# DLRM tower on one core: twelve tables looked up by one-hot products instead of ten, with the work of the lookup divided anew

## The edit

Two tables of 1,250 rows (1 and 4) are now looked up too, in ten chunks each, so that 12 tables with 100 chunks are looked up and 15 tables (four groups a tile instead of five) are gathered. ScalarE makes two one-hots of an eight-chunk table and three of a ten-chunk one, in place (distance and Relu in the same buffer), the Relu over two chunks at a time. TensorE multiplies the `high` and `low` of a chunk one behind the other. The one-hots lie in a ring of 20 chunks, `high` and `low` in rings of three tables. VectorE subtracts ahead of its compares. Two lookups are copied into `cols` at a time. Eleven groups are turned between the lookups instead of eight. The first table is loaded in two halves, and the weights are loaded after table 7. The orders of TensorE, VectorE and ScalarE after the lookups are new, and the last tile's layers use other PSUM places.

```diff
-CHUNKS = 8
-ONEHOT = [3, 6, 7, 8, 12, 13, 17, 18, 21, 24]
+ONEHOT = [3, 6, 7, 1, 8, 12, 13, 4, 17, 18, 21, 24]
+CHUNKS = [10 if f in (1, 4) else 8 for f in ONEHOT]
-    HOTS = 3
-    BY_DVE = 7
-    BY_ACT = CHUNKS - BY_DVE
+    WEIGHTS_AFTER = 7
+    MOST = max(CHUNKS)
+    HOTS = 20
+    HALF = CHUNKS[0] // 2
+    BY_ACT = [3 if n > 8 else 2 for n in CHUNKS]
+    BY_DVE = [n - a for n, a in zip(CHUNKS, BY_ACT)]
+    FIRST = [sum(CHUNKS[:i]) for i in range(NHOT + 1)]
...
-        WARM = 17
-        AFTER = [[], [0], [1], [2], [], [3], [4], [5], [], [6, 7]]
+        AFTER = [[0], [1], [2], [3], [4], [5], [6], [7], [8], [9], [10], []]
         def by_dve(t, g):
-            return (t, g) in ((2, 2), (2, 4), (3, 1), (3, 3), (3, 4))
+            return (t, g) in ((3, 1), (3, 3))
...
             def lookup(i):
-                if i >= 2:
-                    pe.wait_ge(lookup_kept, i - 1)
-                pe.wait_ge(high_made, i + 1)
-                for c in range(CHUNKS):
...
-                    nc.tensor.matmul(ps_lookup(i), high[:, i % 2, c, :], hot(i, c), start=(c == 0), stop=False)
-                pe.wait_ge(low_made, i + 1)
-                for c in range(CHUNKS):
-                    last = nc.tensor.matmul(ps_lookup(i), low[:, i % 2, c, :], hot(i, c), start=False,
-                                            stop=(c == CHUNKS - 1))
-                last.then_inc(looked_up, 1)
+                if i >= 4:
+                    pe.wait_ge(lookup_kept, 2 * (i // 2 - 1))
+                n = CHUNKS[i]
+                for c in range(n):
+                    if i == 0 and c % HALF == 0:
+                        pe.wait_ge(low_made, c // HALF + 1)
+                    elif c == 0:
+                        pe.wait_ge(low_made, i + 2)
+                    if c < BY_DVE[i]:
+                        pe.wait_ge(hot_made_dve, MADE_DVE[i] + c + 1)
                     else:
+                        pe.wait_ge(hot_made_act, MADE_ACT[i] + c - BY_DVE[i] + 1)
+                    chosen = hot(i, c)[:, 0, 0:BATCH]
+                    nc.tensor.matmul(ps_lookup(i), high[:, i % RING, c, :], chosen, start=(c == 0), stop=False)
+                    nc.tensor.matmul(ps_lookup(i), low[:, i % RING, c, :], chosen, start=False, stop=(c == n - 1)
+                                     ).then_inc(hot_used, 1)
...
             gram_products(0, 0, 16)
-            turn_group(1, 3)
-            turn_group(1, 4)
+            turn_group(2, 3)
             gram_products(0, 16, EACH)
-            gram_products(1, 0, 4)
-            turn_group(2, 0)
-            gram_products(1, 4, 12)
-            turn_group(2, 1)
-            gram_products(1, 12, 20)
+            gram_products(1, 0, 20)
             turn_feat(0)
...
-            turn_group(2, 2)
-            turn_group(2, 3)
+            gram_products(2, 0, 6)
             layer2(0, (0,))
-            turn_group(2, 4)
+            gram_products(2, 6, 10)
             layer2(0, (1,))
-            gram_products(2, 0, 4)
             turn_feat(1)
...
             layer1(2, (0,))
-            turn_group(3, 4)
+            gram_products(3, 0, 12)
             layer1(2, (1,))
-            gram_products(3, 0, 10)
+            gram_products(3, 12, 24)
             layer1(2, (2,))
-            gram_products(3, 10, 20)
+            gram_products(3, 24, EACH)
             layer1(2, (3,))
-            gram_products(3, 20, EACH)
             layer2(2, (0, 1))
...
-            make_hot(0)
-            split_low(0)
-            for i in range(NHOT):
-                if i + 1 < NHOT:
-                    make_hot(i + 1)
-                    split_low(i + 1)
+            split_low(0, 0, HALF, 1)
+            make_hot(0, 0, 2)
+            split_low(0, HALF, CHUNKS[0], 2)
+            make_hot(0, 2, BY_DVE[0])
+            for i in range(1, NHOT):
+                split_low(i, 0, CHUNKS[i], i + 2)
+                make_hot(i, 0, BY_DVE[i])
...
             def make_hot(i):
                 act.wait_ge(spread_in[i % RING], 16 * (i // RING + 1))
...
+                if FIRST[i + 1] > HOTS:
+                    act.wait_ge(hot_used, FIRST[i + 1] - HOTS)
+                for c in range(BY_DVE[i], CHUNKS[i]):
+                    nc.scalar.activation(hot(i, c)[:, 0, 0:WIDE], ids_of(i), ACT.Abs, bias=row_of(row_neg, i, c)
+                                         ).then_inc(away_made, 1)
+                for c, n in ((6, 2),) if CHUNKS[i] == 8 else ((7, 1), (8, 2)):
+                    act.wait_ge(away_made, MADE_ACT[i] + c + n - BY_DVE[i])
+                    nc.scalar.activation(hot(i, c, n)[:, :, 0:WIDE], hot(i, c, n)[:, :, 0:WIDE].bitcast(fp32), ACT.Relu,
+                                         bias=1.0, scale=-1.0).then_inc(hot_made_act, n)
+            def keep_lookups(i):
+                act.wait_ge(hot_used, FIRST[i + 2])
+                nc.scalar.copy(cols[:, :, NGATHER + i:NGATHER + i + 2],
+                               psG[i // 2 % 2][:, :, :].rearrange("p f b -> p b f")).then_inc(lookup_kept, 2)
```

More of the change, by code:

```diff
@@ L11 @@
 PAIRS = TABLES * (TABLES - 1) // 2
-CHUNKS = 8
-ONEHOT = [3, 6, 7, 8, 12, 13, 17, 18, 21, 24]
+ONEHOT = [3, 6, 7, 1, 8, 12, 13, 4, 17, 18, 21, 24]
+CHUNKS = [10 if f in (1, 4) else 8 for f in ONEHOT]
 GATHER = [f for f in range(TABLES) if f not in ONEHOT]
 SLOTS = GATHER + ONEHOT
+PARTS, PART, PITCH = 3, 171, 172
+WIDE = PARTS * PART
 def pair_rows():
@@ L39, in dlrm_tower @@
     TILES = BATCH // P
+    LAST = TILES - 1
     SLOT = 32
@@ L47, in dlrm_tower @@
     RING = 3
-    PARTS, PART, PITCH = 3, 171, 172
-    WIDE = PARTS * PART
-    HOTS = 3
-    BY_DVE = 7
-    BY_ACT = CHUNKS - BY_DVE
+    WEIGHTS_AFTER = 7
[5 more added lines that the diff above has]
+    FIRST = [sum(CHUNKS[:i]) for i in range(NHOT + 1)]
+    MADE_DVE = [sum(BY_DVE[:i]) for i in range(NHOT + 1)]
+    MADE_ACT = [sum(BY_ACT[:i]) for i in range(NHOT + 1)]
     ROW_TILES = 2
@@ L58, in dlrm_tower @@
     U1, U2 = H1 // P, H2 // P
+    SIZES = sorted(set(CHUNKS))
+    WARM = 14
     ctx = ExitStack()
@@ L73, in dlrm_tower @@
         spread = sb("spread", [P, RING, PARTS, PITCH], i32)
[L74 to L84, removed]
+        rowI = sb("rowI", [P, len(SIZES), MOST], i32)
+        row_no = sb("row_no", [P, len(SIZES), MOST])
+        row_neg = sb("row_neg", [P, len(SIZES), MOST])
+        small = sb("small", [P, RING, MOST, DIM])
+        high = sb("high", [P, RING, MOST, DIM], fp32r)
+        low = sb("low", [P, RING, MOST, DIM], fp32r)
+        hots = sb("hots", [P, HOTS, WIDE + 1], fp32r)
         cols = sb("cols", [P, BATCH, SLOT])
@@ L105, in dlrm_tower @@
         psH = ps("psH", [P, U1, P])
-        LAST = TILES - 1
         def gram_ps(t, g):
@@ L115, in feat_ps @@
         def feat_ps(t, c):
-            return psH[:, c, :] if t < LAST or c == 0 else psG[LAST % 2][:, c - 1, 0:P]
+            return psH[:, c, :] if t < LAST else psG[0][:, c, 0:P] if c < 2 else psG[1][:, 0, 0:P]
         def h1_ps(t, u):
-            return psH[:, u, :] if t < LAST else psT[u][:, 0, :] if u < 2 else psG[1 - LAST % 2][:, u - 2, 0:P]
+            return psH[:, u, :] if t < LAST or u == 3 else psT[u][:, 0, :] if u < 2 else psG[1][:, 1, 0:P]
         def h2_ps(t, u):
-            return psA[:, u * P:(u + 1) * P] if t < LAST or u == 0 else psH[:, 1, :]
+            return psA[:, u * P:(u + 1) * P] if t < LAST or u == 0 else psG[0][:, 0, 0:P]
         psY = psA[0:1, H2:H2 + P]
         def ps_lookup(i):
-            return psG[1][:, i % 2, :]
+            return psG[i // 2 % 2][:, i % 2, :]
         ids_in = sem("ids_in")
@@ L138, in dlrm_tower @@
         small_in = [sem(f"small_in{i}") for i in range(RING)]
+        half_in = sem("half_in")
         row_ids = sem("row_ids")
@@ L145, in dlrm_tower @@
         away_made = sem("away_made")
-        looked_up = sem("looked_up")
+        hot_used = sem("hot_used")
         lookup_kept = sem("lookup_kept")
@@ L168, in dlrm_tower, with hot, row_of @@
         block = ctx.enter_context(nc.Block())
-        def hot(i, c):
-            made = hot_dve[:, i % HOTS, c, :] if c < BY_DVE else hot_act[:, i % HOTS, c - BY_DVE, :]
-            return made[:, 0:BATCH]
+        def hot(i, c, n=1):
+            at = (FIRST[i] + c) % HOTS
+            return hots[:, at:at + n, :]
         def ids_of(i):
             return spread[:, i % RING, :, 0:PART]
-        WARM = 17
-        AFTER = [[], [0], [1], [2], [], [3], [4], [5], [], [6, 7]]
+        def row_of(rows_at, i, c):
+            return rows_at[:, SIZES.index(CHUNKS[i]), c:c + 1]
+        AFTER = [[0], [1], [2], [3], [4], [5], [6], [7], [8], [9], [10], []]
         def by_dve(t, g):
-            return (t, g) in ((2, 2), (2, 4), (3, 1), (3, 3), (3, 4))
+            return (t, g) in ((3, 1), (3, 3))
         def moved(dve, t, g):
@@ L193, in _, with load_ids @@
             sp.dma_start(idx[:, :, :], ids.rearrange("(t p) f -> p t f", p=P)).then_inc(ids_in, 16)
+            def load_ids(i):
```

(191 more changed lines are left out.)

## The computation

```python
e = jnp.stack([tbl_0[ids[:, 0]], ..., tbl_26[ids[:, 26]]], axis=1)      # 512 x 27 x 128
z = _L0_rec_ref(e, 27)               # einsum('bnd,bmd->bnm'), the 351 pairs i < j
h = jnp.concatenate([z, dense_ctx], axis=1)
h = jnp.maximum(h @ W_top1 + b_top1, 0.0)       # 367 -> 512
h = jnp.maximum(h @ W_top2 + b_top2, 0.0)       # 512 -> 256
y = h @ W_top3                                  # 256 -> 1
```

## The kernel as it stood

| | us |
|---|---|
| median of 3 runs | 119.44 (119.22 to 120.2) |
| the profiled execution's own time | 119.39 |
| its span in the trace | 117.6 |
| PE busy in the span | 99.9 |
| DVE busy | 72.1 |
| ACT busy | 50.7 |
| POOL busy | 71.9 |

### One profiled run, no edit

One profiled execution on the slowest core, in us unless ns is written; L12 is line 12 of the kernel. 1 busy time (PEld: TensorE's weight loads), 2 busy tenths in 40 slices (PEclk: granted clock), 3 DMA queues, 4 the chain that ended last, 5 costly groups with the idle time before them and its releaser, 6 DMA issues.

```text
span 117.6 us, 3379 instructions
## 1 busy us (share of the span) xinstructions
PE 99.9 (85%) x1474; PEld 75.1 (64%) x1474; DVE 72.1 (61%) x108; ACT 50.7 (43%) x80; POOL 71.9 (61%) x75
## 2 busy tenths in 40 slices
PE   5998979797978898989888834997999999968993
PEld 5983637374645464555536723876988898958790
DVE  5399999999999999999993000511621064105300
ACT  5186364487575566647530602410620144022341
POOL 2777787868787777777778777677677720000000
PEclk9999999999999999999999999769999999999999
DMA  2989999665748494822111112121122210000000
GB/s 41 203 325 365 344 247 288 252 214 202 207 157 208 151 221 154 245 95 66 43 46 45 50 45 72 50 60 57 50 60 57 50 45 0 6 6 6 0 0 1
DMA packets 7332, 13.92 MB, mean 118 GB/s; under 512 B 2789, under 2 KB 3301, under 8 KB 7318
## 3 DMA queue, kind: packets, MB, share of 16 engines
q1 hardware_dynamic: 5142, 9.26, 26.0%
q0 software_dynamic: 2176, 4.46, 14.0%
HBM read 13.71 MB, written 0.00 MB: 117 GB/s over the span
## 4 chain that ended last, share of the span: by engine, by line
DVE 47%; PE 36%; issue 9%; DMA 4%; ACT 2%; SPq 0%; DVEq 0%
DVE hot_dve L469 36%; PE psG L334 11%; DVE low L460 9%; PE psH L295 8%; PE psT L258 5%; PE psA L306 4%; DMA spread<-onehot_ids_dram 4%; PE psG L274 2%; PE psA L314 2%; PE psH L284 2%; PE psT L295 1%; PE psG L295 1%; DVE turned L436 1%; ACT cols L565 1%; ACT feat L519 1%
## 5 line engine op out<-in xcount | busy, mean ns | idle before, releaser
L241 POOL DMA_INDIRECT rows<-table_dram,idx x68 | 71.1, 1046 | 22.2 <-issue 20.4
L469 DVE TENSOR_SCALAR hot_dve<-spread,row_no 128x513 fp32r<-128x513 int32 x70 | 46.7, 742 | 1.8 <-DMA spread<-onehot_ids_dram 1.8
L271 PE MATMUL psG<-hot_dve,high 128*128 128x512 f32 x70 | 25.2, 444 | 3.8 <-DVE hot_dve L469 3.5
L274 PE MATMUL psG<-hot_dve,low 128*128 128x512 f32 x70 | 18.9, 410 | 4.0 <-DVE low L460 4.0
L271 PEld LDWEIGHTS psG<-hot_dve,high 128*128 128x128 f32 x70 | 12.6, 188 | 14.5 <-DVE hot_dve L469 12.9
L565 ACT COPY cols<-psG 128x512 f32<-128x512 f32 x10 | 11.0, 1100 | 22.2 <-PE psG L274 22.2
L436 DVE STREAM_TRANSPOSE turned<-psG 128x864 f32<-128x864 f32 x4 | 4.3, 1083 | 26.1 <-PE psG L334 26.1
L334 PE MATMUL psG<-cols 128*32 128x27 f32 x1024 | 14.3, 199 | 6.1 <-issue 5.6
L274 PEld LDWEIGHTS psG<-hot_dve,low 128*128 128x128 f32 x70 | 12.4, 188 | 10.6 <-DVE low L460 8.3
L334 PEld LDWEIGHTS psG<-cols 128*32 128x32 f32 x1024 | 11.8, 114 | 9.3 <-issue 7.9
L507 ACT COPY cols<-psT 128x512 f32<-128x512 f32 (+1 forms) x15 | 8.6, 586 | 12.0 <-PE psT L258 12.0
(11 more groups left out here) (43 smaller groups left out, 59.6 us busy)
## 6 DMA issues: line engine op xcount, KB each, us to landing
small<-smalls_dram SPq DMA_DIRECT2D x10, 512.0 KB, 5.3
spread<-onehot_ids_dram SPq DMA_DIRECT2D x10, 258.0 KB, 4.2
rows<-table_dram,idx POOLq DMA_INDIRECT x68, 3.1
w<-w_dram SPq DMA_DIRECT2D x2, 512.0 KB, 7.2
w<-w_dram SPq DMA_DIRECT2D x1, 222.0 KB
idx<-ids_dram SPq DMA_DIRECT2D x1, 54.0 KB, 2.2
feat<-dense_dram SPq DMA_DIRECT2D x1, 32.0 KB, 8.0
w<-b_dram SPq DMA_DIRECT2D x1, 2.0 KB
```

Of the source, the lines that this page charges most:

```text
L241: pool.indirect_dma_start(rows[:, t % ROW_TILES, s, :], None, tables[f], bass.IndirectOffsetOnAxis(ap=idx[:, t, f:f + 1], axis=0)).then_in ...
L271: nc.tensor.matmul(ps_lookup(i), high[:, i % 2, c, :], hot(i, c), start=(c == 0), stop=False)
L274: last = nc.tensor.matmul(ps_lookup(i), low[:, i % 2, c, :], hot(i, c), start=False, stop=(c == CHUNKS - 1))
L469: nc.vector.tensor_scalar(hot_dve[:, i % HOTS, c, 0:WIDE], ids_of(i), row_no[:, c:c + 1], None, ALU.is_equal).then_inc(hot_made_dve, 1)
```

## A guess before measuring

The prediction took VectorE to bound the lookups and TensorE the part behind them. From 119.4 us it added 5.5 for the lookups and took off 2.3 for transposes and 1.0 for stalls and tail: 121.6 us, range 117.0 to 125.0.

## On the chip

Run time went up by 7.4%.

The changed kernel takes 128.58 us (median of 4 runs, 127.63 to 129.56) against 119.33 us for the kernel before: 1.074 times as long, 95% interval 1.064 to 1.084. It is 9.2 us slower. Some executions of a kernel are slower than others (117.49 to 122.13 us in seven of the kernel before), most of them at a lower mean granted clock, so ratios are taken from the faster ones of each kernel, and mean clocks stand beside times that are less than 2% apart. The profiled execution took 128.22 us, with a span of 126.5 us (before: 117.6).

A forecast was written before the change was run, and what follows sets the result against it.

The forecast's parts named there:

- the direction: Whole kernel: predicted slower, 121.6 us after 119.4; chance 0.62 for slower, 0.14 within 1%, 0.24 for faster.
- VectorE sets the pace of the lookups: Lookup stage: waits go from compare to compare, 5.73 us a table, 57.3 us for ten; 62.8 us after the change.
- The stage ends 5.5 us later: End of the lookup stage: 74 compares and 100 subtracted chunks on VectorE cost 48.5 + 14.3 = 62.8 us, 5.5 us later.
- Twenty-one transposes fewer, and a shorter tail: Behind the lookups: 18 transposes instead of 39 give 2.3 us; 1 us more off for the stalls and shorter tail.
- The stalls in which nothing is waited for stay nearly whole: TensorE's small products behind the lookups: stalls of 5.6 us in four places stay nearly whole.
- The rival: Small products: stalls come from the old order and vanish, 5.6 us off, near 117 us; only faster overall given, 0.24.
- a shortage of instructions: Small products' densest stretch: what the stalls look like, so the new order, packing products closer, should leave them.
- The earlier end of the gathers gains nothing: Behind the lookups: gathers ending earlier save no time, since no wait there is for a gather.
- The sum: Whole kernel: 119.4 + 5.5 - 2.3 - 1.0 = 121.6 us, range 117.0 to 125.0.

## Looking back

### Why the direction was right and the size too small

The main cause of the slowdown is the two further tables: their 14 more compares and 20 more subtracted chunks fall on VectorE, the engine that sets the pace of the lookups. With the weights loaded behind the last table, the new way of looking up takes 125.65 us with twelve tables and 110.98 us with ten, 14.7 us apart. VectorE's work in the lookups is 63.04 us in the one and 51.09 in the other; 14 x 0.656 + 20 x 1.14/8 = 12.0 us is the price that the trace of the kernel before gives for the difference. The small products start at 71.98 and 60.68 us, so 11.3 us of the 14.7 arise in the lookups. The other 3.4 us cannot be put down to the tables: behind the lookups the kernel with ten tables has the order of the kernel before, and its profiled execution lost 1.7 us of full TensorE speed to the half clock there, against some 5 us with twelve tables.

The spans of the profiled executions show the parts of the change. Looking up the ten old tables in the new way takes 7.7 us off (117.6 to 109.9 us; by the runs 0.937 times the kernel before). Of these, 5.6 us lie in the lookups; the other 2.1 are about what the stalls in which nothing is waited for differ by (3.4 against 5.6 us), and their cause is open. The two tables add 14.0 us (to 123.9), 11.3 of them in the lookups. The early place of the weights adds 2.6 us (to 126.5): 4.0 more in the lookups, 1.4 less behind them.

- *VectorE sets the pace of the lookups; 74 compares and 100 subtracted chunks instead of 70 and 80 make the stage 5.5 us longer.* Right: VectorE's work grew from 57.27 to 63.07 us, by 5.80 us. Outside the two waits for a table it stands still nowhere, while TensorE's weight loads wait 18.5 us for its one-hots, so neither TensorE nor ScalarE sets the pace. In the kernel with ten tables and six compares each a table takes 5.06 us instead of 5.73.
- *The stage ends 5.5 us later.* This step failed. The small products start 9.7 us later, because VectorE also waits 4.17 us for tables (0.70 for the first, 3.47 for the ninth). The prediction costed the loads at nothing, although the diff moves 1.25 MB of weights (512 + 512 + 222 KB) from the start into the middle of the lookups. At the start the DMA engines are as full in the kernel before (share 0.94 and 1.09 from 6 to 18 us), but three tables are issued ahead of the weights there and VectorE waits for none of the later ones. In the middle the DMA engines are full (share 1.08, 284 GB/s), and a table whose load takes 6.5 us in the median lands after 11.6 us. With the weights moved behind the last table, by one constant, VectorE's 3.5 us wait is gone, the small products start 4.0 us earlier and the time falls from 128.58 to 125.65 us.
- *Twenty-one transposes fewer, and a shorter tail, take 3.3 us off behind the lookups.* This term was mis-sized: that part became 0.8 us shorter. The transposes did go, but the new order brought out waits that the prediction put at nothing: TensorE reaches layer 2 before ScalarE has kept layer 1 and waits 1.5 us in three places, and it waits 0.4 us more for layer 2 to be kept, where the kernel before has no such wait. Most of it comes from the place of the small products: with two runs of them put back behind the last unit of layer 1, the wait for layer 1 falls to 0.4 us. Of the 2.5 us that are missing, these waits are 1.9; most of the rest is that the stalls and the tail were to give 1.0 us and the stalls gave 0.3.
- *The stalls in which nothing is waited for stay nearly whole.* Right: 5.3 us after, 5.6 before. The rival, that they vanish with the new order and the kernel ends near 117 us, did not happen. What makes them was not tried, so that they are a shortage of instructions stays a guess. They do not go by the order alone: with the order of the kernel before and the ten tables looked up in the new way they were 3.4 us.
- *The earlier end of the gathers gains nothing.* Right: the last gather goes out at 80 us of 126.5, and TensorE waits for none behind the lookups. Nor would the 68 gathers of ten tables have held back a faster lookup stage: with ten tables in the new way the small products start 5.6 us earlier than before, and TensorE still waits for no gather behind the lookups.

The sum was 7.0 us short (121.6 against 128.6). In the profiled executions, 4.2 us of that lie before the small products: the waits for tables, as the 0.3 us by which VectorE's work was underpriced are made up at its start and end. Another 2.5 us are the gain behind the lookups that did not come. The last 0.3 us are the difference between the medians and the profiled executions.

### What to carry to other kernels

Work moved from an engine that nobody waits for (here GpSimd's gathers, behind the lookups) to the one that sets the pace is paid in full there, however well the rest of a change is done: price each part of a composite change by itself, since a gain of 7.7 us lay hidden here under a loss of 16.6. A transfer that is moved to where the data is "not needed yet" must be costed against the transfers that are needed there. And work that is taken away from a full engine gives back its time only if the new order brings out no new wait: here 21 transposes fewer were to give 2.3 us, and waits of 1.9 us appeared.

### What was not expected of the hardware

The copy of two looked-up tables at once (512 pieces of 8 bytes, 128 bytes apart) has two durations. In the kernel with ten tables, by pairs of columns 17, 19, 21, 23 and 25:

```profile
21.34 1.07 ACT L565 COPY cols<-psG 128x1024 f32<-128x1024 f32 x1
31.39 1.96 ACT L565 COPY cols<-psG 128x1024 f32<-128x1024 f32 x1
41.07 1.08 ACT L565 COPY cols<-psG 128x1024 f32<-128x1024 f32 x1
52.72 1.96 ACT L565 COPY cols<-psG 128x1024 f32<-128x1024 f32 x1
59.41 1.01 ACT L565 COPY cols<-psG 128x1024 f32<-128x1024 f32 x1 [3.82 <-PE psG L286]
```

The pairs from columns 17, 21 and 25 take 1.01 to 1.08 us, those from 19 and 23 take 1.96 us. Counted from the start of a row of `cols`, columns 19 and 20 lie at bytes 76 to 83 and cross a multiple of 16; 17 and 18 at 68 to 75 do not. With twelve tables the pairs from 15, 19 and 23 cross, and take 1.94 us each, against 1.01 to 1.10 us for the others. The Trainium skill, in "SBUF — State Buffer", section "Door 1: The DMA port swizzle", says that SBUF has lines of 16 bytes and that each access that crosses to a new line pays a penalty; the measured durations agree with it. That the copy pays for crossings, and not for something else that goes by these columns, was not tried by moving a column.

The granted clock fell to half (1.2 of 2.4 GHz) behind the stalls of the small products, in both kernels for about as long (in the changed kernel it also fell between 54 and 58 us, behind the hole at table 8, where VectorE went on without idle time). First the kernel before, then the changed one, in windows of 1 us (the clock is the third number from the end):

```profile
75.00:76.00 1.00, 1.00 (x65) 0.94 (x56) 0.66 (x2) 1.00 (x3) 0.82 (x1) 0.57 0.21 57
76.00:77.00 1.00, 1.00 (x12) 0.67 (x11) 0.00 (x0) 0.42 (x2) 0.69 (x2) 0.50 0.21 53
```

```profile
89.00:90.00 1.00, 1.00 (x6) 1.00 (x6) 1.00 (x2) 0.10 (x1) 0.00 (x0) 0.50 0.00 0
90.00:91.00 1.00, 1.00 (x7) 1.00 (x7) 0.36 (x1) 0.90 (x2) 0.00 (x0) 0.50 0.00 0
```

In the microseconds before, TensorE had stood still for 1.9 and 1.6 us in the first and for 1.8 and 1.9 us in the second, with no releaser. Each time about 1.7 us of full speed are lost, so the clock does not explain the difference between the two. The Trainium skill, in "TensorE: Matmul & The Clock Gate", section "Part 1: The HAM clock gate", says that the clock is gated by how busy TensorE was a little earlier; these rows agree with it.
